# Three graph layers and a label layer: two low parts of the activations behind y, half of the normalization a step earlier

### What is the reference?

```python
def layernorm(x, gamma, beta):
    mu = jnp.mean(x, axis=-1, keepdims=True)
    var = jnp.var(x, axis=-1, keepdims=True)
    return (x - mu) * jax.lax.rsqrt(var + EPS) * gamma + beta
...
for l in range(3):
    si = x @ attn_w[l, :d]
    sj = x @ attn_w[l, d:]
    scores = si[:, :, None] + sj[:, None, :] + attn_b[l]
    scores = jnp.where(scores >= 0, scores, 0.2 * scores)
    scores = jnp.where(mask, scores, -jnp.inf)
    attn = jax.nn.softmax(scores, axis=-1)
    h = layernorm(x + jnp.einsum('bij,bjd->bid', attn, x), g1[l], beta1[l])
    ff = jax.nn.gelu(h @ W1[l] + b1[l], approximate=False) @ W2[l] + b2[l]
    x = layernorm(h + ff, g2[l], beta2[l])
...
# before: x = relu(layernorm(x)); behind: a residual, a last layernorm with relu,
# h @ weights.T summed over two directions, and bias[adj].sum(axis=2)
```

### Which lines change?

On VectorE, in a slot that makes y, the low parts of chunks 1 and 2 leave the ends of steps 2 and 3 and both stand directly behind y, ahead of the scores and the statistics of y. On ScalarE, the normalization of tiles 0 and 1 moves from step 5 to step 4, behind the exponentials; tiles 2 and 3 stay in step 5.

```diff
+        BEHIND_Y = (2, 3)
...
-                    if c == 5 and v.there():
+                    if c in (4, 5) and v.there():
 
                         act.wait_ge(y_rstd, v.done(2, 2))
-                        for r in range(R):
+                        for r in HALVES[c - 4]:
                             nc.scalar.activation(xn[:, r, :], y[:, r, :], ACT.Identity, bias=shift[:, LN_Y, r:r + 1],
                                                  scale=rstd[:, LN_Y, r:r + 1]).then_inc(xn_ready, 1)
...
+            def low_part(u, chunk):
+                dve.wait_ge(act_hi_ready, u.done(C, chunk + 1))
+                nc.vector.scalar_tensor_tensor(out=act_lo[:, chunk % RING, :], in0=ps_h[(u.j * C + chunk) % HELD][:, :], scalar=SA,
+                                               in1=act_hi[:, chunk % RING, :], op0=ALU.mult, op1=ALU.subtract).then_inc(act_lo_ready, 1)
...
                                                            in1=hb[v.j % 2][:, 2 * i:2 * i + 2, :], op0=ALU.mult,
                                                            op1=ALU.add).then_inc(y_ready, 1)
+                    if tail_step and now.there():
+                        for step in BEHIND_Y:
+                            low_part(now, step - 1)
                     if c == (6 if j == -1 else 3) and s.there():
...
-                    of, chunk = (v, C - 1) if c == 0 else (now, c - 1)
-                    if of.there():
-                        dve.wait_ge(act_hi_ready, of.done(C, chunk + 1))
-                        nc.vector.scalar_tensor_tensor(out=act_lo[:, chunk % RING, :], in0=ps_h[(of.j * C + chunk) % HELD][:, :], scalar=SA,
-                                                       in1=act_hi[:, chunk % RING, :], op0=ALU.mult,
-                                                       op1=ALU.subtract).then_inc(act_lo_ready, 1)
+                    if c == 0 and v.there():
+                        low_part(v, C - 1)
+                    if c > 0 and now.there() and not (v.there() and c in BEHIND_Y):
+                        low_part(now, c - 1)
                     if tail_step:
                         aggregate(LN_Y, y_mv, v.done(R, R), y_var)
```

### What does the profiler show before the change?

The page is one execution under the profiler, slowest core; times in us unless marked ns, Lnnn a source line. Parts: engine busy times, 40 slices in busy tenths (PEclk is TensorE's granted clock), DMA queues, the critical chain, the costliest instruction groups (busy, mean ns, idle before and its releaser), DMA issues.

```text
span 1341.8 us, 25110 instructions
## 1 busy us (share of the span) xinstructions
PE 1276.4 (95%) x8496; PEld 889.4 (66%) x8496; DVE 1117.5 (83%) x3242; ACT 1062.1 (79%) x1735; POOL 869.1 (65%) x1153
## 2 busy tenths in 40 slices
PE   5999999989999999999999999999999999999996
PEld 5676666656666667676676766767676676766664
DVE  6788888887988889888888888889888878888755
ACT  3677877878788878887888788878978887688884
POOL 2446766766676757666767666767665766567783
PEclk9999999999999999999999999999999999999998
DMA  8211211303223231140323114132230311121133
GB/s 278 41 48 32 37 48 32 77 17 71 59 33 90 49 72 36 30 93 17 72 52 69 39 17 100 24 72 56 46 78 17 65 40 32 32 46 27 40 87 102
DMA packets 177679, 76.28 MB, mean 57 GB/s; under 512 B 146128, under 2 KB 173840, under 8 KB 177552
## 3 DMA queue, kind: packets, MB, share of 16 engines
q1 hardware_dynamic: 177552, 74.69, 24.9%
HBM read 32.72 MB, written 8.39 MB: 31 GB/s over the span
## 4 chain that ended last, share of the span: by engine, by line
PE 47%; DVE 21%; ACT 20%; issue 9%; POOL 2%; DMA 1%; SPq 0%; ACTq 0%; POOLq 0%; DVEq 0%
PE ps_h L1046 18%; PE ps_f L1059 18%; DVE dots_junk L863 6%; ACT ps_h L692 5%; DVE act_lo L988 4%; PE ps_a L1101 4%; ACT y L741 4%; ACT L692 2%; ACT L736 2%; DVE stats L881 2%; ACT act_hi L696 2%; PE ps_a L1146 2%; PE ps_t L1084 2%; PE ps_a L1114 1%; DVE stats L836 1%
## 5 line engine op out<-in xcount | busy, mean ns | idle before, releaser
L1046 PE MATMUL ps_h<-ht,w_hi 128*128 128x512 f16 x1536 | 459.2, 381 | 19.3 <-DVE act_lo L988 16.2
L1059 PE MATMUL ps_f<-w_hi,act_hi 128*128 128x256 f16 x1536 | 418.9, 273 | 14.1 <-DVE y L889 14.1
L1059 PE MATMUL ps_f<-w_lo,act_hi 128*128 128x256 f16 x1536 | 418.8, 273 | 0.0
L1059 PE MATMUL ps_f<-w_hi,act_lo 128*128 128x256 f16 x1536 | 418.8, 273 | 0.0
L692 ACT ACTIVATE ps_h<-ps_h,b_f 128x512 f32<-128x512 f32 x384 | 251.2, 654 | 177.3 <-PE ps_h L1046 176.3
L988 DVE SCALAR_TENSOR_TENSOR act_lo<-ps_h,act_hi 128x512 f16<-128x512 f32 x384 | 263.4, 686 | 137.8 <-ACT act_hi L696 133.9
L1046 PE MATMUL ps_h<-ht,w_lo 128*128 128x512 f16 x768 | 292.1, 380 | 0.0
L542 POOL TENSOR_TENSOR rstd<-var,half 128x4 f32<-128x4 f32 x128 | 147.4, 1151 | 165.5 <-DVE neg_mean L846 158.8
L696 ACT ACTIVATE act_hi<-ps_h 128x512 f16<-128x512 f32 x384 | 229.3, 597 | 12.1
L1046 PEld LDWEIGHTS ps_h<-ht,w_hi 128*128 128x128 f16 x1536 | 147.6, 98 | 134.3 <-DVE act_lo L988 24.6
L1059 PEld LDWEIGHTS ps_f<-w_hi,act_hi 128*128 128x128 f16 x1536 | 150.4, 98 | 69.2 <-issue 22.9
(11 more groups left out here) (106 smaller groups left out, 1929.5 us busy)
## 6 DMA issues: line engine op xcount, KB each, us to landing
x_in<-in_x SPq DMA_DIRECT2D x16, 512.0 KB, 4.7
stage<-in_x SPq DMA_DIRECT2D x16, 512.0 KB, 4.4
out<-stage SPq DMA_DIRECT2D x32, 256.0 KB, 2.2
stage<-in_w SPq DMA_DIRECT2D x6, 1024.0 KB, 7.9
adjt_in<-in_adj_t SPq DMA_DIRECT2D x32, 128.0 KB, 2.9
adj_in<-in_adj SPq DMA_DIRECT2D x16, 128.0 KB, 2.6
attn_r<-in_attn_w SPq DMA_DIRECT2D x1, 768.0 KB, 5.0
ht<-h_hi SPq DMA_TRANSPOSE x48, 3.1
```

The source lines that it names most:

```text
L1046: mm = nc.tensor.matmul(ps_h[(v.j * C + c) % HELD][:, :], a[:, v.p, k, c * P:(c + 1) * P], ht[v.j % 2][:, b, :, k, :], start=(k == 0 and n ...
L1059: mm = nc.tensor.matmul(ps_f[r // 2][:, r % 2, :], a[:, c % RING, r * P:(r + 1) * P], b[:, v.p, c, :], start=(c == 0 and r % 2 == 0 and n ...
```

### How fast was the old version?

| | |
|---|---|
| time, median of 3 runs | 1344.66 us (1342.86 to 1345.52) |
| the profiled execution | 1343.69 us, span 1341.8 us |
| PE (TensorE) busy | 1276.4 us, 95% |
| DVE (VectorE) busy | 1117.5 us, 83% |
| ACT (ScalarE) busy | 1062.1 us, 79% |
| POOL (GpSimd) busy | 869.1 us, 65% |
| mean granted clock of TensorE | 0.994 |

### Did it help?

New time over old: 0.9831, so faster.

The changed kernel took 1321.41 us (median of 4 runs, 1320.25 to 1321.68), the kernel before 1345.09 us beside it: ratio 0.9831, 95% interval 0.9817 to 0.9846. By these medians that is 23.7 us faster, by the ratio 22.7 and by the spans of the profiled executions 22.0; it is three times the 7.7 us forecast, and the time lies outside the range of 1329 to 1347.

The account below looks back on a forecast made before the run. TensorE, busy 95% of the span, sets the pace; its 30.3 us of waits for low parts and y can still be won. 1344.7 less 5 (order) less 3 (earlier normalization) gives 1337 us, range 1329 to 1347.

Parts of the forecast that it names:

- That the kernel gets faster, by both parts of the change: Whole kernel: 1344.7 less 5 for the order less 3 for the earlier normalization gives 1337 us; chance of faster 0.62.
- The order of the low parts, counted at a net 5 us: TensorE's waits for y and at step 5 shrink; much comes back as longer waits at step 6; net 5 us.
- the 10 us counted: At y, 18 waits of TensorE lose at most 0.6 us each, near 10 us, before the give-back at step 6.
- Two long dot products per slot become short: VectorE, slot's start: two per slot take 0.42 rather than 0.94 us; steps 2 and 3 up to 1 us less behind.
- What that is worth, counted at 3 us because only some slots wait: TensorE's wait at step 6 shortens as VectorE is less behind; counted 3 us, since only some slots wait.
- The later Gelu of step 5 is not on TensorE's path: ScalarE: Gelu comes 1.0 us later; its low part is ready 2.5 us before the next slot's first product; no cost.
- GpSimd gets its first tiles about 2 us sooner: First two tiles of x reach GpSimd about 2 us sooner, so it ends sooner and fewer dot products are long.
- The feared loss of 10 us: Where y waits for TensorE, chunk 1's low part adds 0.6 us; with 25 slots and later Gelu, 1355 us; slower 0.19.

### Why was the prediction wrong?

The main cause of the 23.7 us: VectorE, on whose low parts and y TensorE waits, got time back, because GpSimd finishes x sooner and no longer stretches VectorE's dot products. These fell from 264.3 to 205.4 us. With the early normalization alone the kernel took 1328.6 us (ratio 0.9889); with 62 us of dot products added to that kernel it took 1360.8 us, past the 1344.2 us of the kernel before, with VectorE as busy as there (1119.4 against 1117.5 us). So the gain of the early normalization hangs on VectorE's time, and not on GpSimd being free sooner for the scale on which ScalarE waits: that wait, 27.9 us before and 8.7 us after, was back at 28.3 us with the dot products added. The smaller part of the 23.7 us is the order of the low parts, which alone gave 1334.3 us (0.9936). The parts add up within their intervals: 0.9936 times 0.9889 is 0.9826, and the full change measured 0.9831.

- **That the kernel gets faster, by both parts of the change: right.** The forecast was 1337 us, a gain of a third of what came.
- **The order of the low parts, counted at a net 5 us: right in mechanism, small in size.** With the order alone the kernel was 9.1 us faster. TensorE's waits for y fell from 14.1 to 4.5 us, close to the 10 us counted. The give-back was as described in the slot that the prediction read: waits of 1.00, 0.61 and 0.31 us became 0.39 us for y and 1.57 us for the low part of chunk 3, and the slot went from 28.6 to 28.5 us. But that slot has another tensor's low part (1.75 us) in front of that of chunk 3. The first slots have none, and there the gain stayed: slots 1 to 9 became 5.1 us shorter, slots 18 to 38 only 0.7 us. (The prediction has y right behind the low part of chunk 1; 0.5 us of statistics stand between them, which changes nothing, as y came 0.6 us sooner as counted.)
- **Two long dot products per slot become short: right in kind, a little small.** 193 took over 0.7 us before and 68 after, 125 fewer or 2.6 per slot. That is 58.9 us of VectorE time, 1.2 us per slot, where up to 1 us was forecast.
- **What that is worth, counted at 3 us because only some slots wait: this step failed.** The early normalization alone measured 14.8 us, about five times the term. The count priced the time given back by the wait at step 6 alone. In fact VectorE's lateness is passed on within the slot: less of it shortened the wait for y from 17.2 to 1.2 us and that of the first product of chunk 5 from 13.2 to 5.9. Against a kernel that kept VectorE's load and only had ScalarE's new order (1360.8 us), the shorter dot products were worth 32 us. From the other side, with none of the change but half of two dot products per slot left out, 24.7 us less of VectorE's time made the kernel 10.2 us faster.
- **The later Gelu of step 5 is not on TensorE's path, since its low part had 2.5 us to spare: wrong, and the term of nothing that stood for it failed.** That was the slack of one kind of slot. In the three kinds that repeat from slot 18 to 38 it was 0.7, 2.4 and 4.1 us, and in the first kind the low part came 1.1 us later. Summed over the trace, the wait of the next slot's first product for that low part rose from 4.8 to 16.4 us in the full change, and to 21.0 us with the early normalization alone. With VectorE's time put back, what remained above the kernel before was 16.6 us; that the late Gelu alone costs this is argued from the place of the wait, as no run moved it alone. The two errors had opposite signs, so part of the first was hidden by luck; the larger one won.
- **GpSimd gets its first tiles about 2 us sooner: too little.** Slot by slot it was 2.6 us in the median and 3.0 us in the mean. Behind the exponentials the two tiles now stand ahead of a table load of 1.28 us, a Gelu and a high part, 2.5 us together, and the rest of the slot also came sooner.
- **The feared loss of 10 us, with a low part behind a y that waits for TensorE: not seen.** VectorE waits more for TensorE ahead of y (21.0 to 56.6 us), which is spare time; the wait for the low part of chunk 3 grew only from 4.7 to 7.8 us.

### What carries over to other kernels?

Where an engine's instructions come in two lengths, find out what runs beside the long ones: moving that work, on a third engine, can be worth more than reordering the engine that is late. Price time given back to a late engine by all the waits that it feeds, not by the waits of one slot; and take the slack of a moved instruction in every kind of slot (here 0.7, 2.4 and 4.1 us) before calling it off the path. A slot in the middle of the program need not stand for its beginning: the new order saved 5.1 us in slots 1 to 9 and 0.7 us in slots 18 to 38. A wait removed at one place mostly moves: here 13.1 us at one place were worth 3 us.

### What did the runs show of the hardware?

- A dot product of 128x256 in fp32 on VectorE took either 0.41 to 0.49 us or, in the median, 0.94 us, in every kernel here. Each one over 0.7 us had GpSimd busy beside it for over two thirds of its time, but not each one beside GpSimd was long (60 of 128 stayed short in the changed kernel). 26 products of GpSimd that such short ones overlapped by over 0.2 us took 1.00 us in the median instead of 0.73: one of the two engines lost time.
- A dot product cut to half its width still took 0.70 and 0.76 us in the mean beside GpSimd, and 0.34 us at the shortest. Halving two of eight per slot gave back 24.7 us rather than 40.
- The contention moved in part: the scaling of the exponentials (128x512, two inputs) now meets GpSimd and went from 33.2 to 49.1 us in all, which the shorter dot products outweigh.
- Holding GpSimd back until all four tiles were there, which let it start about 5 us later in the slot, cost 46 us against the full change, more than the 14.8 us that the early start had won by itself.
